# Six experts' weights loaded during the node update, and part of the routing's lane values and list placement made on ScalarE

## The chip, the cores and the metric

The kernel runs on one core of a Trainium2 chip. The metric is device time in microseconds for one execution, median of the runs; lower is better. The engines named here are TensorE (PE, and PEld for its weight loads), VectorE (DVE), ScalarE (ACT), GpSimd (POOL) and SyncE (SP), which here only issues transfers. The 16 DMA engines of the core carry them out.

## The reference

A graph attention layer is followed by a feed-forward layer with eight experts, on 6250 nodes of 512 features and 100,000 edges. Cut to what matters:

```python
x = x + gnn(layernorm(x), src, dst, ...)             # attention per destination node, 8 heads of 64
xf = layernorm(x)
topk_logits, topk_idx = top_k(xf @ Wr + br, 1)       # one expert of 8 for each node
gates = softmax(topk_logits, axis=1)                 # of one value: 1
for e in range(8):
    h = relu(xf @ W1[e] + b1[e])                     # 512 -> 256
    oe = h @ W2[e] + b2[e]                           # 256 -> 512
    out = out + where(topk_idx == e, gate * oe, 0)
x = x + out
```

All eight experts' weights are 8 x (512 x 256 + 256 x 512) f32 values, 8.4 MB; the biases, spread over 128 partitions, are another 3 MB in the on-chip memory.

## The kernel before, in words

The kernel has five phases, and at the end of each all engines meet: preparation (projections), messages, node update, routing, and the expert stage. Nodes are handled in 49 tiles of 128.

*Node update* (`node_update_phase`, L914). For each tile SyncE loads the summed messages (`upd_agg`, L950) and the input rows (`upd_xt`, L951), five tiles ahead of the step it is in, and stores the finished rows (`x_rows<-upd_row`, L955) of the tile before. The store waits until VectorE has normalised the tile. ScalarE divides the sums by the denominators, head by head (L1034, eight activations a tile), takes a square root (L1040) and copies the transposed tile out of PSUM (L1045). VectorE adds (L988), makes the mean and variance, normalises (L999) and keeps the routing logits (L1004). TensorE transposes (L1070) and multiplies by the routing matrix (L1077). Loads have a ring of eight buffers. Finished rows have a ring of four, so the addition L988 of tile i + 4 waits for the store of tile i. The helper `tiles` writes the first eight tiles out, runs a loop of four turns of eight tiles, and writes the last nine out.

*Routing* (`route_phase`, L1091). VectorE picks each node's expert, counts, and gives every node a slot in a list ordered by expert; the list is cut in 56 tiles of 128. A slot is a pair: the list tile (`tile_of`) and the row in it (`row_of`). The list itself is built by matmuls. For the 49 node tiles, in seven chunks of seven: `here` (L1192) compares the tile number with 0 to 55; `value` (L1194 and L1195) multiplies that by the lane number and by the number of the tile's first node; `place` (L1199) is a 0/1 matrix that compares the row with 0 to 127. TensorE sums place x value in PSUM (L1230). GpSimd makes `place` for chunks 4 and 6 (`ON_POOL`, L1144), VectorE for the other five. At the end VectorE makes the table of experts by list tile (L1202 to L1206) and turns the sums into node numbers (L1208 to L1212). ScalarE has no part in this phase. SyncE issues the bias and weight transfers for the expert stage at the beginning of it (L1133 to L1137), 18 in all, each of which adds 16 to the semaphore `f.loaded`.

*Expert stage* (`ffn_phase`). GpSimd gathers the rows of each list tile by node number (L1265), VectorE normalises them (L1287), TensorE transposes (L1355) and multiplies by the expert's weights (L1362, L1377). VectorE and TensorE wait for all 18 transfers of `f.loaded` before they begin.

A `Chain` (`link`) makes VectorE wait for its own last instruction before the next one. The order on each engine is the order in which the code is written.

Of the kernel before, what the change touches and what calls it, by code (L numbers as in the profile page):

```python
# [6 lines left out]
BF16 = mybir.dt.bfloat16  # L7
# [6 lines left out]
P = 128  # L14
N = 6250
E = 100000
D = 512
# [895 lines left out]

def node_update_phase(nc, c, x, sums, x1_rows, Wr, br):  # L914

    R = 8
    with ExitStack() as ctx:
# [25 lines left out]
        def _(sp):  # L943
# [9 lines left out]
            def store(i, r):  # L953
                sp.wait_ge(xn_ready, i + 1)
                sp.dma_start(x1_rows[bass.ds(i * P, P), :], row[:, r]).then_inc(row_out[r], 16)  # L955

            def step(i, r, k):
                if exists(i + 5):
                    load(i + 5, (r + 5) % R)
                if not isinstance(i, int) or i > 0:  # L960
                    store(i - 1, (r + 3) % 4)
# [129 lines left out]
def route_phase(nc, c, f, W1, b1, W2, b2):  # L1091
# [3 lines left out]
    NC = NT // C  # L1095
    ON_POOL = (4, 6)
    with ExitStack() as ctx:
# [19 lines left out]
        place = sb("place", [P, NT, P], BF16)  # L1117
        here = sb("here", [P, C, FT], BF16)
        value = sb("value", [P, NT, 2, FT], BF16)
# [7 lines left out]
        rows_known, valued, listed = sem("rows_known"), sem("valued"), sem("listed")  # L1127
        placed, placed_far = sem("placed"), sem("placed_far")
        block = ctx.enter_context(nc.Block())

        @block.sync
        def _(sp):
            sp.dma_start(f.b1b[:, :], b1.rearrange("(o e) n -> o (e n)", o=1).broadcast_to([P, NX * HID])).then_inc(f.loaded, 16)  # L1133
            sp.dma_start(f.b2b[:, :], b2.rearrange("(o e) n -> o (e n)", o=1).broadcast_to([P, NX * D])).then_inc(f.loaded, 16)
            for e in range(NX):
                sp.dma_start(f.w1[:, :, e * HID:(e + 1) * HID], W1[e].rearrange("(k p) n -> p k n", p=P)).then_inc(f.loaded, 16)
                sp.dma_start(f.w2[:, :, e * D:(e + 1) * D], W2[e].rearrange("(k p) n -> p k n", p=P)).then_inc(f.loaded, 16)  # L1137

        @block.gpsimd
        def _(pool):  # L1140
            pool.wait_ge(rows_known, 1)
            for ch in ON_POOL:
                for t in range(C * ch, C * ch + C):
                    ins = pool.tensor_scalar(place[:, t], c.lane[:, :], row_of[:, t:t + 1], None, ALU.is_equal)  # L1144
                ins.then_inc(placed_far, 1)

        @block.vector
        def _(dve):
# [41 lines left out]
            for ch in range(NC):  # L1190
                at = slice(C * ch, C * ch + C)
                link(dve.tensor_tensor(here[:, :, :], c.count[:, 0:FT].unsqueeze(1).broadcast_to([P, C, FT]),  # L1192
                                       tile_of[:, at].unsqueeze(2).broadcast_to([P, C, FT]), ALU.is_equal))
                dve.tensor_scalar(value[:, at, 0], here[:, :, :], lane1[:, 0:1], None, ALU.mult)  # L1194
                link(dve.tensor_tensor(value[:, at, 1], here[:, :, :], first_node[:, at].unsqueeze(2).broadcast_to([P, C, FT]),  # L1195
                                       ALU.mult))
                dve.engine_nop().then_inc(valued, 1)
                if ch not in ON_POOL:
                    dve.tensor_tensor(place[:, at], c.lane[:, :].unsqueeze(1).broadcast_to([P, C, P]),  # L1199
# [15 lines left out]
        def _(pe):  # L1215
# [3 lines left out]
            pe.matmul(ps_tot[:, :], c.ones16[:, :], flat, start=True, stop=True).then_inc(counted, 1)  # L1219
            near, far = 0, 0  # L1220
            for ch in range(NC):
                pe.wait_ge(valued, ch + 1)
                if ch in ON_POOL:
                    far += 1
# [234 lines left out]
def gnn_ffn(nc, x, src, dst, W_src, b_src, W_dst, b_dst, W_val, b_val, attn_l, attn_r, Wr, br, W1, b1, W2, b2, y):  # L1459
# [6 lines left out]
    with ExitStack() as ctx:  # L1466
# [5 lines left out]
        message_phase(nc, c, table, dst_rows, sums)  # L1472
        node_update_phase(nc, c, x, sums, x1_rows, Wr, br)
        f = FfnWeights(nc, ctx)
        route_phase(nc, c, f, W1, b1, W2, b2)
        ffn_phase(nc, c, f, x1_rows, y)
# [21 lines left out]
```

## Time and profile before

| | before |
|---|---|
| median of 3 runs | 1759.82 us (1759.77 to 1760.47) |
| the profiled execution | 1756.76 us |
| its span | 1754.5 us |
| PE busy | 1475.3 us (84%) |
| DVE busy | 1288.4 us (73%) |
| ACT busy | 531.8 us (30%) |
| POOL busy | 959.5 us (55%) |
| moved by DMA | 374.15 MB, mean 213 GB/s |

The span is the part of the profiled execution that the profile covers. Busy time is the time in which an engine has an instruction in work; the shares are means over phases of very different kind. On the time axis the preparation ends near 180 us, the messages near 1316 us, the node update at 1464 us and the routing at 1496 us; the rest is the expert stage. "DMA share" is the busy time of packets over 16 engines; it can pass 1, because packets of one engine can overlap a little.

### The profile page before, as it was taken

Reading aid. Unit: us, or ns where it says so; the run is one execution under the profiler, and the core shown is the slowest. Engines: PE = TensorE matmul, PEld = TensorE weight load, DVE = VectorE, ACT = ScalarE, POOL = GpSimd, SP = SyncE. Lnnn points to the kernel's source line nnn. Section 1 sums busy time; section 2 is a strip of 40 time slices with the busy share of each in tenths; the row PEclk is TensorE's granted clock in tenths of the full one; section 3 lists DMA queues with packets and bytes.
Section 4 is the critical chain, followed back from the end, with each engine's and each line's share of the span. In section 5 each row is a group of like instructions: output and inputs, shape, how many; then the busy total and the mean of one; then the engine's idle time right before and its main releaser. Section 6 shows DMA issues by size and latency. Waiting matters only on the chain. (4 is left out here: it accounts for less than half of the span.)

```text
span 1754.5 us, 40495 instructions
## 1 busy us (share of the span) xinstructions
PE 1475.3 (84%) x8584; PEld 1199.5 (68%) x8585; DVE 1288.4 (73%) x3475; ACT 531.8 (30%) x2033; POOL 959.5 (55%) x1087
## 2 busy tenths in 40 slices
PE   2999949888898888888888878988886994799996
PEld 2888837667676677767667667766676994566664
DVE  5756658888787788878878778788767998455553
ACT  0231112222222222222223223333228992122221
POOL 0300037777777777777777777777740003444442
PEclk9999978999999899989999999999895555899998
DMA  5443348777888888888888888888859987433331
GB/s 165 149 133 133 133 148 246 239 236 241 242 244 247 243 249 243 245 248 250 254 256 255 247 254 254 269 254 261 253 160 287 288 276 259 147 123 119 122 117 41
DMA packets 136684, 374.15 MB, mean 213 GB/s; under 512 B 23344, under 2 KB 27442, under 8 KB 136204
## 3 DMA queue, kind: packets, MB, share of 16 engines
q0 software_dynamic: 75968, 250.03, 47.9%
q1 hardware_dynamic: 53036, 95.10, 16.4%
q10 hardware_dynamic: 7488, 27.27, 4.5%
q14 instruction: 170, 1.39, 0.2%
q8 instruction: 22, 0.36, 0.1%
HBM read 320.29 MB, written 54.70 MB: 214 GB/s over the span
## 5 line engine op out<-in xcount | busy, mean ns | idle before, releaser
L567 POOL DMA_INDIRECT msg_rows<-node_table,msg_index x832 | 796.6, 957 | 237.8 <-issue 222.9
L838 PE MATMUL msg_ps_sum<-msg_message,msg_hot 128*128 128x260 f32 x3328 | 835.7, 405 | 35.1 <-DVE msg_message L626 29.5
L838 PEld LDWEIGHTS msg_ps_sum<-msg_message,msg_hot 128*128 128x128 f32 x3328 | 645.4, 200 | 140.9 <-issue 40.1
L626 DVE TENSOR_TENSOR msg_message<-msg_rows,msg_ps_chain 128x2048 f32<-128x2048 f32 x208 | 473.1, 2274 | 0.2 <-issue 0.2
L740 ACT COPY msg_stage<-logit 128x48 bf16 x832 | 190.6, 231 | 169.6 <-issue 101.6
L823 PEld LDWEIGHTS msg_ps_chain<-msg_stage,msg_hotT 128*128 128x128 bf16 x2496 | 86.6, 96 | 172.5 <-issue 144.7
L823 PE MATMUL msg_ps_chain<-msg_stage,msg_hotT 128*128 128x16 bf16 x2496 | 93.5, 170 | 120.5 <-ACT msg_stage L740 106.0
L608 DVE TENSOR_SCALAR msg_hot<-lane,step_dst 128x128 f32<-128x128 f32 x832 | 186.5, 294 | 0.0
L438 PE MATMUL prp_ps_v<-proj,prp_xT 128*128 128x264 f32 x784 | 183.9, 388 | 0.0
L746 ACT ACTIVATE msg_ps_chain<-msg_z 128x32 f32<-128x32 f32 x208 | 41.8, 201 | 464.2 <-DVE msg_z L620 338.6
L438 PEld LDWEIGHTS prp_ps_v<-proj,prp_xT 128*128 128x128 f32 x784 | 146.4, 192 | 22.8
L617 DVE TENSOR_TENSOR msg_z<-msg_rows,msg_ps_chain 128x32 f32<-128x32 f32 x208 | 38.1, 183 | 138.5 <-issue 96.8
L1272 POOL DMA_INDIRECT out<-ffn_yo,nodes x56 | 56.8, 1014 | 118.2 <-DVE ffn_yo L1300 115.9
L1144 POOL TENSOR_SCALAR rou_place<-lane,rou_row_of 128x128 bf16<-128x128 f32 x14 | 15.6, 1133 | 180.6 <-DVE rou_row_of L1187 180.6
L1362 PE MATMUL ffn_ps_h<-w,ffn_xT 128*128 x448 | 107.2, 382 | 4.0 <-ACT ffn_xT L1332 3.4
L1377 PE MATMUL ffn_ps_y<-w,ffn_hT 128*128 x224 | 105.4, 593 | 0.6 <-ACT ffn_hT L1337 0.6
L1034 ACT ACTIVATE upd_rst<-upd_agg,upd_den 128x64 f32<-128x64 f32 x392 | 98.8, 337 | 8.7 <-DVE upd_den L981 8.7
L1299 DVE TENSOR_TENSOR ffn_yo<-ffn_ps_y,b2b 128x512 f32<-128x512 f32 x56 | 38.7, 692 | 74.4 <-PE ffn_ps_y L1377 74.4
L1362 PEld LDWEIGHTS ffn_ps_h<-w,ffn_xT 128*128 128x128 f32 x448 | 81.1, 191 | 14.4 <-issue 5.4
L1077 PEld LDWEIGHTS upd_ps_r<-upd_wr,upd_xT 128*128 128x128 f32 x392 | 89.6, 334 | 0.0
L558 POOL MEMSET msg_junk<- 1x9 f32 x1 | 0.1, 98 | 156.8 <-POOLq L125 156.8
L1077 PE MATMUL upd_ps_r<-upd_wr,upd_xT 128*128 128x8 f32 x392 | 84.0, 344 | 0.0
(187 smaller groups left out, 1312.3 us busy)
## 6 DMA issues: line engine op xcount, KB each, us to landing
msg_dst_wide<-dst_rows ACTq DMA_DIRECT2D x52, 512.0 KB
msg_rows<-node_table,msg_index POOLq DMA_INDIRECT x832
node_table<-prp_row SPq DMA_DIRECT2D x49, 260.0 KB, 2.0
sums<-msg_out SPq DMA_DIRECT2D x49, 260.0 KB
upd_agg<-sums SPq DMA_DIRECT2D x49, 260.0 KB, 3.6
x_rows<-upd_row SPq DMA_DIRECT2D x49, 257.0 KB, 3.7
prp_xt<-in_x SPq DMA_DIRECT2D x48, 256.0 KB, 2.7
upd_xt<-in_x SPq DMA_DIRECT2D x48, 256.0 KB, 4.4
```

The source lines that it names most:

```text
L438: ins = pe.matmul(ps_v[s][:, half, 0:PROJ // 2], xT[:, s, k * P:(k + 1) * P], w.proj[:, k, half * (PROJ // 2):(half + 1) * (PROJ // 2)], s ...
L567: pool.indirect_dma_start(out=rows[:, r, j], out_offset=None, in_=table, in_offset=bass.IndirectOffsetOnAxis(ap=index[:, r, j:j + 1], axis ...
L608: ins = dve.tensor_scalar(hot[:, q, j], c.lane[:, :], c.step_dst[:, bass.ds(g * G + j, 1)], None, ALU.is_equal)
L626: dve.tensor_tensor(message[:, b, :, 0:D].rearrange("p g (h f) -> p g h f", h=H), rows[:, q, :, 0:D].rearrange("p g (h f) -> p g h f", h=H ...
L740: ins = act.copy(stage[:, b, j].rearrange("p a l -> p (a l)"), c.logit3[:, bass.ds(at, 6 * H)])
L823: ins = pe.matmul(ps_er[e][:, j], hotT[:, e, j], stage[:, b, j, part], start=part == 0, stop=part == 2)
L838: ins = pe.matmul(ps_sum[:, half * BANK:][:, bass.ds(at, SUM // 2)], hot[:, q, j], message[:, q % 2, j, half * (SUM // 2):(half + 1) * (SU ...
L1034: ins = act.activation(rst[:, s, h * HD:(h + 1) * HD], agg[:, r, h * HD:(h + 1) * HD], ACT.Identity, scale=den[:, s, h:h + 1])
L1077: ins = pe.matmul(ps_r[s][:, :], xT[:, s, k * P:(k + 1) * P], wr[:, k], start=k == 0, stop=k == KC - 1)
L1272: pool.indirect_dma_start(out=y, out_offset=bass.IndirectOffsetOnAxis(ap=c.nodes[:, t:t + 1], axis=0), in_=yo[:, t % 2], in_offset=None, b ...
L1362: ins = pe.matmul(ps_h[:, s], xT[:, s, k * P:(k + 1) * P], f.w1[:, k, bass.ds(e * HID, HID)], start=k == 0, stop=k == KC - 1)
L1377: ins = pe.matmul(ps_y[s][:, :], hT[:, s, k * P:(k + 1) * P], f.w2[:, k, bass.ds(e * D, D)], start=k == 0, stop=k == HC - 1)
```

## The change

Twelve of the sixteen weight transfers are issued in the node update: at the third and seventh of each eight tiles SyncE issues W1 or W2 of one expert, for experts 0 to 5. The routing still issues the biases and experts 6 and 7. The weights' buffers are therefore set aside before the node update.

In the routing ScalarE makes the lane half of `value` for all seven chunks (an activation `Identity` with the lane number as scale) and `place` for chunks 4 and 6: seven activations `Square` of (lane - row), one for each node tile, and one `Relu` of (1 - square) over all seven, which is 1 where lane and row agree and 0 elsewhere. GpSimd makes `place` for chunk 5 only. `here` now has a buffer of its own for each chunk. VectorE no longer waits between the second half of `value` and `place`.

```diff
-def node_update_phase(nc, c, x, sums, x1_rows, Wr, br):
+def node_update_phase(nc, c, f, x, sums, x1_rows, Wr, br, W1, W2):
...
+            def load_first(e):
+                sp.dma_start(f.w1[:, :, bass.ds(e * HID, HID)], W1[bass.ds(e, 1)].rearrange("o (k p) n -> p (o k) n", p=P)).then_inc(f.loaded, 16)
+
+            def load_second(e):
+                sp.dma_start(f.w2[:, :, bass.ds(e * D, D)], W2[bass.ds(e, 1)].rearrange("o (k p) n -> p (o k) n", p=P)).then_inc(f.loaded, 16)
+
             def step(i, r, k):
                 if exists(i + 5):
                     load(i + 5, (r + 5) % R)
+                if r == 2:
+                    load_first(k)
+                if r == 6:
+                    load_second(k)
                 if not isinstance(i, int) or i > 0:
                     store(i - 1, (r + 3) % 4)
...
-    ON_POOL = (4, 6)
+    ON_POOL, ON_ACT = (5,), (4, 6)
...
-            for e in range(NX):
+            for e in range(NT // 8, NX):
                 sp.dma_start(f.w1[:, :, e * HID:(e + 1) * HID], W1[e].rearrange("(k p) n -> p k n", p=P)).then_inc(f.loaded, 16)
                 sp.dma_start(f.w2[:, :, e * D:(e + 1) * D], W2[e].rearrange("(k p) n -> p k n", p=P)).then_inc(f.loaded, 16)
...
+        @block.scalar
+        def _(act):
+            def value_lanes(ch):
+                at = slice(C * ch, C * ch + C)
+                act.wait_ge(here_ready, ch + 1)
+                act.activation(value[:, at, 0], here[:, at], ACT.Identity, scale=lane1[:, 0:1]).then_inc(lanes_valued, 1)
+
+            def place_chunk(ch, n):
+                for j in range(C):
+                    t = C * ch + j
+                    act.activation(square[:, j], c.lane[:, :], ACT.Square, bias=away[:, t:t + 1]).then_inc(squared, 1)
+                act.wait_ge(squared, C * (n + 1))
+                act.activation(place[:, C * ch:C * ch + C], square[:, :, :], ACT.Relu, bias=c.ones[:, 0:1],
+                               scale=-1.0).then_inc(placed_act, 1)
+                act.wait_ge(placed_act, n + 1)
+
+            value_lanes(0)
+            act.wait_ge(away_ready, 1)
+            place_chunk(ON_ACT[0], 0)
+            for ch in range(1, 4):
+                value_lanes(ch)
+            place_chunk(ON_ACT[1], 1)
+            for ch in range(4, NC):
+                value_lanes(ch)
...
-                link(dve.tensor_tensor(here[:, :, :], c.count[:, 0:FT].unsqueeze(1).broadcast_to([P, C, FT]),
-                                       tile_of[:, at].unsqueeze(2).broadcast_to([P, C, FT]), ALU.is_equal))
-                dve.tensor_scalar(value[:, at, 0], here[:, :, :], lane1[:, 0:1], None, ALU.mult)
-                link(dve.tensor_tensor(value[:, at, 1], here[:, :, :], first_node[:, at].unsqueeze(2).broadcast_to([P, C, FT]),
-                                       ALU.mult))
-                dve.engine_nop().then_inc(valued, 1)
-                if ch not in ON_POOL:
+                dve.tensor_tensor(here[:, at], c.count[:, 0:FT].unsqueeze(1).broadcast_to([P, C, FT]),
+                                  tile_of[:, at].unsqueeze(2).broadcast_to([P, C, FT]), ALU.is_equal).then_inc(here_ready, 1)
+                if ch == 0:
+                    dve.wait_ge(rows_known, 1)
+                    dve.tensor_scalar(away[:, :], row_of[:, :], -1.0, None, ALU.mult).then_inc(away_ready, 1)
+                dve.wait_ge(here_ready, ch + 1)
+                dve.tensor_tensor(value[:, at, 1], here[:, at], first_node[:, at].unsqueeze(2).broadcast_to([P, C, FT]),
+                                  ALU.mult).then_inc(valued, 1)
+                if ch not in ON_POOL + ON_ACT:
...
                 pe.wait_ge(valued, ch + 1)
-                if ch in ON_POOL:
+                pe.wait_ge(lanes_valued, ch + 1)
+                if ch in ON_ACT:
+                    on_act += 1
+                    pe.wait_ge(placed_act, on_act)
+                elif ch in ON_POOL:
                     far += 1
                     pe.wait_ge(placed_far, far)
...
-        node_update_phase(nc, c, x, sums, x1_rows, Wr, br)
         f = FfnWeights(nc, ctx)
+        node_update_phase(nc, c, f, x, sums, x1_rows, Wr, br, W1, W2)
         route_phase(nc, c, f, W1, b1, W2, b2)
```

SyncE in the node update before, from the loads of tile 7 on; `w` is the weights' buffer, and the semaphore in brackets is what an instruction waits for:

```order
L950 DMA upd_agg<-sums 128x520
L951 DMA upd_xt<-in_x 128x512
L955 DMA x_rows<-upd_row 128x514 [waits upd_xn_ready]
L950 DMA upd_agg<-sums 128x520 [waits upd_added]
L951 DMA upd_xt<-in_x 128x512
L955 DMA x_rows<-upd_row 128x514 [waits upd_xn_ready]
```

The same place in the changed kernel:

```order
L950 DMA upd_agg<-sums 128x520
L951 DMA upd_xt<-in_x 128x512
L958 DMA w<-in_L_ffn_W 128x4x256
L955 DMA x_rows<-upd_row 128x514 [waits upd_xn_ready]
L950 DMA upd_agg<-sums 128x520 [waits upd_added]
```

W1 of an expert stands between the loads and the store and waits for nothing; W2 stands four tiles on in the same way.

VectorE in the routing before, one chunk whose placement it makes and the beginning of the next (`rou_` is the prefix of the routing's tiles):

```order
L1192 TENSOR_TENSOR rou_here<-count,rou_tile_of 128x392
L1194 TENSOR_SCALAR rou_value<-rou_here,rou_lane 128x7x56 [waits rou_ordered]
L1195 TENSOR_TENSOR rou_value<-rou_here,rou_first_node 128x7x56
L1197 ISA [waits rou_ordered]
L1199 TENSOR_TENSOR rou_place<-lane,rou_row_of 128x896
L1192 TENSOR_TENSOR rou_here<-count,rou_tile_of 128x392
```

VectorE in the changed kernel, from the last chunk whose placement it makes (chunk 3) to the end of chunk 5:

```order
L1230 TENSOR_TENSOR rou_here<-count,rou_tile_of 128x392
L1236 TENSOR_TENSOR rou_value<-rou_here,rou_first_node 128x7x56 [waits rou_here_ready]
L1239 TENSOR_TENSOR rou_place<-lane,rou_row_of 128x896
L1230 TENSOR_TENSOR rou_here<-count,rou_tile_of 128x392
L1236 TENSOR_TENSOR rou_value<-rou_here,rou_first_node 128x7x56 [waits rou_here_ready]
L1230 TENSOR_TENSOR rou_here<-count,rou_tile_of 128x392
```

The lane half of `value` and the wait behind its second half are gone; chunks 4 to 6 have no placement here.

ScalarE before, from the last square root of the node update to the expert stage:

```order
L1040 ACTIVATE upd_std<-upd_row,eps 128x1 [waits upd_moments]
L1045 COPY upd_xT<-upd_ps_t 128x512 [waits upd_routed,upd_transposed] x2
L917 UNCONDITIONAL_BRANCH
L1327 UNCONDITIONAL_BRANCH [waits barrier_Pool_Activation_PE_DVE_SP_release]
L1332 COPY ffn_xT<-ffn_ps_x 128x512 [waits ffn_x_turned] x2
```

ScalarE in the changed kernel's routing:

```order
L1165 ACTIVATE rou_value<-rou_here,rou_lane 128x7x56 [waits rou_here_ready]
L1170 ACTIVATE rou_square<-lane,rou_away 128x128 [waits rou_away_ready]
L1170 ACTIVATE rou_square<-lane,rou_away 128x128 x6
L1172 ACTIVATE rou_place<-rou_square,ones 128x896 [waits rou_squared]
L1165 ACTIVATE rou_value<-rou_here,rou_lane 128x7x56 [waits rou_here_ready,rou_placed_act]
L1165 ACTIVATE rou_value<-rou_here,rou_lane 128x7x56 [waits rou_here_ready] x2
L1170 ACTIVATE rou_square<-lane,rou_away 128x128 x7
```

A second Relu and the lane values of chunks 4, 5 and 6 follow. There is no load of an activation table among them.

## Rows read from the trace of the kernel before

**Rows 1.** Busy time by stage: stretch, its length, each engine, PEclk, DMA share, GB/s.

```profile
1328.00:1442.00 114.00, 107.67 (x493) 103.54 (x493) 105.21 (x370) 111.97 (x418) 0.00 (x0) 0.50 0.95 290
1464.00:1497.00 33.00, 6.56 (x51) 4.33 (x51) 28.89 (x73) 0.00 (x0) 15.64 (x14) 0.50 0.98 350
```

**Rows 2.** Chain of waits, 1496 to 1504 us: start, length, what.

```profile
1497.17 1.05 POOL ffn_rows L1265
...
1498.52 3.53 DMA ffn_rows<-x_rows,nodes
```

**Rows 3.** Timeline of the routing: start, length, engine, line, operation.

```profile
1476.88 15.64 POOL L1144 TENSOR_SCALAR rou_place<-lane,rou_row_of 128x128 bf16<-128x128 f32 x14 [180.59 <-DVE rou_row_of L1187]
1476.96 0.70 DVE L1192 TENSOR_TENSOR rou_here<-count,rou_tile_of 128x392 bf16<-128x392 f32 x1
...
1479.69 0.55 DVE L1192 TENSOR_TENSOR rou_here<-count,rou_tile_of 128x392 bf16<-128x392 f32 x1
...
1480.28 0.42 DVE L1194 TENSOR_SCALAR rou_value<-rou_here,rou_lane 128x392 bf16<-128x392 bf16 x1
1480.61 0.56 DVE L1195 TENSOR_TENSOR rou_value<-rou_here,rou_first_node 128x392 bf16<-128x392 bf16 x1
...
1481.21 1.13 DVE L1199 TENSOR_TENSOR rou_place<-lane,rou_row_of 128x896 bf16<-128x896 f32 x1
1482.27 0.56 DVE L1192 TENSOR_TENSOR rou_here<-count,rou_tile_of 128x392 bf16<-128x392 f32 x1
...
1493.10 0.61 DVE L1202 TENSOR_TENSOR rou_reached<-count,rou_cum 1x448 f32<-1x448 f32 x1
...
1493.17 0.83 PE L1230 MATMUL rou_ps_list<-rou_value,rou_place 128*128 128x112 bf16 x7 [0.56 <-DVEq L1197]
...
1494.81 0.22 DVE L1208 COPY rou_listed_f<-rou_ps_list 128x56 f32<-128x56 f32 x1
```

**Rows 4.** ScalarE: groups by shape (busy us, mean ns), one stretch of the timeline.

```profile
L1034 ACT ACTIVATE upd_rst<-upd_agg,upd_den 128x64 f32<-128x64 f32 x392 | 98.8, 337 | 8.7 <-DVE upd_den L981 8.7
L390 ACT ACTIVATE prp_step_rows<-prp_edge_rows,prp_block_start 128x128 f32<-128x128 int32 x7 | 2.2, 389 | 0.0
L396 ACT COPY step_dst<-prp_ps_e 128x128 f32<-128x128 f32 x7 | 1.6, 269 | 5.2 <-PE prp_ps_e L458 5.2
L417 ACT CAST prp_dst<-prp_step_rows 128x896 bf16<-128x896 f32 x1 | 0.9, 939 | 0.0
...
1442.62 2.02 ACT L1034 ACTIVATE upd_rst<-upd_agg,upd_den 128x64 f32<-128x64 f32 x8
```

**Rows 5.** Transfers by line: count, size, median us to landing; SyncE's last weight issue.

```profile
upd_xt<-in_x SPq DMA_DIRECT2D x48, 256.0 KB, 4.4
w<-in_L_ffn_W SPq DMA_DIRECT2D x16, 512.0 KB, 10.6
ffn_rows<-x_rows,nodes POOLq DMA_INDIRECT x56, 3.3
...
1486.83 1.97 SPq L1137 DMA_DIRECT2D w<-in_L_ffn_W  x1
```

**Rows 6.** Timeline of the node update, SyncE's issues and one VectorE addition.

```profile
1372.44 0.33 SPq L951 DMA_DIRECT2D upd_xt<-in_x  x1
...
1394.57 0.33 SPq L951 DMA_DIRECT2D upd_xt<-in_x  x1
...
1440.35 0.34 SPq L955 DMA_DIRECT2D x_rows<-upd_row  x1
...
1448.34 0.68 DVE L988 TENSOR_TENSOR upd_row<-upd_xt,upd_rst 128x512 f32<-128x512 f32 x1
```

**Rows 7.** SyncE's queue: packets, MB, share; 1340 to 1440, then 1470 to 1490.

```profile
q1 hardware_dynamic: 15738, 28.84, 94.5%
...
q1 hardware_dynamic: 4850, 7.42, 104.3%
```

**Rows 8.** Instructions by tile, the stores `x_rows<-upd_row`, 1345 to 1367 us.

```profile
DMA to landing us min/median/max: 3.4/3.7/4.1
```

More of the change, by code:

```diff
@@ L1117, in route_phase @@
         place = sb("place", [P, NT, P], BF16)
-        here = sb("here", [P, C, FT], BF16)
+        here = sb("here", [P, NT, FT], BF16)
+        away = sb("away", [P, NT])
+        square = sb("square", [P, C, P])
         value = sb("value", [P, NT, 2, FT], BF16)
@@ L1127, in route_phase @@
         rows_known, valued, listed = sem("rows_known"), sem("valued"), sem("listed")
-        placed, placed_far = sem("placed"), sem("placed_far")
+        placed, placed_far, placed_act = sem("placed"), sem("placed_far"), sem("placed_act")
+        here_ready, lanes_valued, away_ready, squared = sem("here_ready"), sem("lanes_valued"), sem("away_ready"), sem("squared")
         block = ctx.enter_context(nc.Block())
@@ L1219, in _ @@
             pe.matmul(ps_tot[:, :], c.ones16[:, :], flat, start=True, stop=True).then_inc(counted, 1)
-            near, far = 0, 0
+            near, far, on_act = 0, 0, 0
             for ch in range(NC):
                 pe.wait_ge(valued, ch + 1)
-                if ch in ON_POOL:
+                pe.wait_ge(lanes_valued, ch + 1)
[3 more added lines that the diff above has]
+                elif ch in ON_POOL:
                     far += 1
```

## The prediction

> **What bounds the kernel now.** I read the busy time by stage first. The change touches two stages that follow each other: the node update (about 1316 to 1464 us) and the routing (1464 to 1496 us). In the node update ScalarE is busy 111.97 of 114 us [rows 1], so ScalarE sets its pace; the DMA engines stand at a share of 0.95 beside it, which is the number to keep in mind. In the routing ScalarE does nothing, VectorE is busy 28.9 of 33 us, TensorE 6.6, and the DMA share is 0.98 [rows 1], most of it the expert weights.
>
> Next the chain of waits around the start of the expert stage: it comes from GpSimd's first gathers, through the second gather's transfer, to VectorE and TensorE [rows 2]. The gathers need the finished node list, so the last VectorE instruction of the routing is what the expert stage starts from. From there TensorE has work without a gap that matters, so a microsecond won at the end of the routing is a microsecond of the kernel.
>
> Then the timeline of the routing [rows 3]. Seven chunks of the list follow each other on VectorE: from 1476.96 (first L1192) to 1493.10 (L1202), 16.14 us. The reader is to see that an instruction starts as soon as the one before it has ended or a little earlier, and that TensorE (last seven matmuls at 1493.17, 0.83 us) and GpSimd (its 14 placements take 15.64 us) are never late. VectorE alone is the bound.
>
> **The change part by part.** *VectorE.* A chunk whose placement VectorE makes takes 1482.27 - 1479.69 = 2.58 us: 0.59 from L1192 to L1194, 0.33 to L1195, 0.60 to L1199, 1.06 to the next L1192 [rows 3]. L1194 goes to ScalarE (-0.33), and the placement no longer waits for L1195 to be finished: started 0.08 early as L1195 is now behind L1194, and without the 0.04 of the wait, it costs 0.48 in place of 0.60. New chunk: 0.59 + 0.48 + 1.06 = 2.13. Four chunks are of this kind (five before); the three others take 0.59 + 0.48 = 1.07. With the new `away` (49 elements, 0.17 like its neighbours) and 0.15 for the first, longer L1192: 4 x 2.13 + 3 x 1.07 + 0.32 = 12.05 us, so L1202 starts at 1489.0 in place of 1493.10. The expert table behind it takes 1494.81 - 1493.10 = 1.71, to 1490.7: VectorE by itself would win 4.1 us.
>
> *ScalarE.* No row shows `Square` of a 128 x 128 tile, but one shows an activation of that shape with a per-partition operand: 389 ns; without such an operand it is 269, and a cast of 896 elements to bf16 without one 939 [rows 4]. Eight in a row of 337 ns take 2.02 us, so each starts 0.24 after the one before, 0.10 before that one ends. Seven squares: 6 x 0.29 + 0.39 = 2.14; the Relu of 896 elements 0.94 to 1.06, taken as 1.06 because it has such an operand; a wait of 0.04 before it: 3.24 us for a chunk. Lane values of 392 elements, between 389 and 1060 ns by size: 0.62, or 0.52 apart.
> Now the order in time. Lane values 0 start with the first `here` (1477.7), chunk 4's placement ends at 1481.5, lane values 1 and 2 end at 1482.7 behind it, lane values 3 wait for VectorE's fourth `here` (1484.1) and end at 1484.8. Chunk 6's placement ends at 1487.9, lane values 4, 5, 6 at 1488.6, 1489.1, 1489.6. The wait is new for TensorE: it cannot take chunk 4 before 1488.6, then has three chunks of 0.83, to 1491.1. With the semaphore's way VectorE copies the list at 1491.2 in place of 1494.81: **-3.6 us**. So ScalarE, not VectorE, is last by half a microsecond.
> Bounds: if activations did not overlap at all, the second placement ends at 1488.6, the list is at 1491.8, and 3.0 are won; if ScalarE is faster than I take it, VectorE's 4.1 is the end. GpSimd keeps one chunk, seven of the 1.13 us operations, ready at 1484.8: hidden by nearly four microseconds.
>
> I weighed the Trainium skill here, ScalarE: Activation LUTs, section What ACT_TABLE_LOAD costs: it gives 280 ns plus 0.833 ns an element with a per-partition operand, which is 387 ns for the squares (the row says 389), 1026 for the Relu and 607 for the lane values. By that the placement is 3.2 us and the sum is the same.
>
> *The gathers.* The second took 3.53 us [rows 2] while weights had just drained; the median of all 56 is 3.3 [rows 5]. Nothing else uses the queues then: **-0.2 us**. It cannot be the weights that hold the expert stage afterwards: behind the two bias transfers only four remain, while before the last was issued at 1486.83 and one takes 10.6 us to land [rows 5], so to about 1497.4. That is why this half has to come with the other: with all sixteen still in the routing, a list at 1491 would have met weights at 1497.
>
> *Node update.* SyncE issues twelve transfers more, one every fourth tile, right behind the loads of tile i+5 and ahead of the store of tile i-1. For that store SyncE waits on VectorE anyway, so the issue itself costs nothing. What counts is the DMA engines' time. One turn of the loop of eight tiles takes 1394.57 - 1372.44 = 22.13 us [rows 6], so four tiles 11.06. Their own traffic takes 94.5% of it [rows 7]: 10.45. A weight transfer is 0.524 MB; the weights alone moved 7.42 MB in 20 us at a share of 104.3% [rows 7], 371 GB/s, which makes 1.41 us at that share or 1.47 at a share of one. Together 11.92 in 11.06: a share of 1.08, which is more than the 1.04 that a full queue showed. If 1.04 is the limit, four tiles need 11.43, 0.37 too much; over eleven groups a backlog of 4.1 us grows up. The first that a backlog reaches is VectorE's wait for a store: the store issued at 1440.35 is wanted at 1448.34 by the addition four tiles on [rows 6], 8.0 us later, and lands after 3.7 [rows 8]. That is a reserve of 4.3 us, which just holds a mean backlog of 4.1 but not quite the weight transfer that stands in front of the last stores. Loads have more: they are issued five tiles ahead and land after 4.4 us [rows 5]. Bounds: nothing (the queue takes it all), and, at a limit of one, 0.86 x 11 = 9.5, less 4.3: 5.2. I take **+0.5 us**, near the end that the 104.3% row supports.
>
> A rule of the Trainium skill speaks for the lower end: DMA: Bandwidth & Descriptors, section Where 436 GB/s comes from, says that between HBM and SBUF the HBM side binds, at about 358 GB/s. The traffic here would be (3.19 + 0.52) MB in 11.06 us, 336 GB/s, under that line, and the sum would be -3.8. The trace agrees only in part, since it shows 371 GB/s, above the rule's figure, for pure loads, and only 288 at a share of 0.945 for loads mixed with stores.
>
> **Sum.** -3.6 - 0.2 + 0.5 = -3.3 us. Against the profiled execution's own 1756.76 us (its span of 1754.5 and 2.3 around it) that is 1753.5. The runs' median is 1759.82, 3.06 above that execution, so the forecast for the median is 1756.5.
>
> **The rivals.**
> *The queue takes the weights whole.* For it: the loads alone reach 371 GB/s, and SyncE has idle time to issue them. Against it: the share of 0.95 in the mixed traffic. Time: -3.8, 1756.0, up to -4.3 with VectorE as the end: 1755.5.
> *The node update stretches.* The limit is a share of one, the reserve goes early and VectorE then waits for stores at L988's place, ScalarE behind it. For it: 306 GB/s is all that the mixed traffic makes of a full share (288 / 0.945). Against: full queues have shown 1.04. Time: +5.2 - 3.8 = +1.4, 1761.2.
> *Slower: the reserve is no help.* The same mechanism, but the store behind a weight transfer lands later than 8.0 us from its issue almost from the start, because it queues behind 1.4 us of weights and the loads. Then the whole 9.5 us is paid in the node update: 9.5 - 3.8 = +5.7, 1765.5. It decides from the point where a store's time to landing passes 8.0 us; 3.7 + 1.4 = 5.1 without a backlog speaks against.
> *ScalarE is later than I think.* If squares and Relu took twice as long (6.5 us a chunk), the first placement would end at 1484.7, the second at 1492.8, and the list be ready at 1496.0, 1.2 later than now: +1.2 - 0.2 = +1.0, 1760.8. The rows of the same shapes speak against it.
>
> **How the numbers follow.** A difference of 0.2% (3.5 us) is about what a measurement of this kernel can tell from no change: faster means below 1756.3, slower above 1763.3. Chances: the forecast 0.43, the queue takes all 0.30, the node update stretches 0.13, slower 0.09, ScalarE late 0.05. The forecast's own range is 1755.9 to 1757.6, so it lies on the edge and gives about 0.13 to faster; with most of the second case that makes faster 0.42, same 0.48, slower 0.10. The range takes in the second case and the third's bound: 1755.0 to 1761.3.
>
> **What would show it.** The first `here` to the start of `reached` is 12.05 us; `Square` takes 0.39 us each and the ScalarE placement 3.2; the last seven matmuls end near 1491.1 on the old time axis, about 2.1 us after VectorE is through with the chunks; the gathers start 3.6 us earlier behind the routing's start. In the node update the loop's turn stays within 0.1 of 22.13 us, the DMA share is at or above 1.0, and stores land later with each turn, to 7 or 8 us. It is wrong if VectorE's waits for stores add up to over a microsecond, if landing times stay near 4 us (then the queue had room), if a table load stands in the routing, or if TensorE waits for ScalarE beyond chunk 4's start.

## The result, and the profile after

| | before | changed |
|---|---|---|
| median of 15 runs each | 1760.47 us (1756.87 to 1763.21) | 1755.02 us (1752.84 to 1758.83) |
| ratio to before, 95% interval | | 0.9971 (0.9963 to 0.9979) |
| the profiled execution | 1756.76 us | 1757.21 us |
| its span | 1754.5 us | 1755.2 us |

The changed kernel is faster, by 5.1 us with an interval of 3.7 to 6.5. The forecast was 3.3 us faster. Two later series of the same program gave 0.9983 (0.9974 to 0.9993) and 0.9985 (0.9974 to 0.9996), 3.0 and 2.6 us. The medians themselves differ by 5.5, 3.7 and 3.6 us in the three series. So the first series is at the far end of three that overlap, and the profile has to say how much was won.

The two profiled executions can't be compared by their ends: the changed one is even 0.7 us longer, because its node update begins 2.6 us later, at the end of two phases whose code is the same. So I cut them at the same instructions. The node update runs from SyncE's first issue (`upd_wr`) to the first VectorE instruction of the routing (`rou_zeros`), the routing from there to the copy of the list sums (`rou_listed_f`), and the expert stage from the first gather to the end of the span.

| profiled execution | node update | routing to the copy | first gather to first normalise | first gather to the end |
|---|---|---|---|---|
| before | 147.64 | 30.63 | 3.60 | 257.3 |
| changed | 148.16 | 26.92 | 3.51 | 258.6 |

The routing is 3.71 us shorter, the node update 0.52 longer, the first normalise comes 0.1 us sooner behind its gather. The last column is dealt with at the end; it is the clock.

The changed routing, in the timeline (start, length, engine, line, operation). It answers to [rows 3]:

```profile
1467.30 0.10 DVE L1189 MEMSET rou_zeros<- 128x49 f32 x1 [0.36 <-PEq L917]
...
1480.09 0.70 DVE L1230 TENSOR_TENSOR rou_here<-count,rou_tile_of 128x392 bf16<-128x392 f32 x1
...
1481.35 2.14 ACT L1170 ACTIVATE rou_square<-lane,rou_away 128x128 f32<-128x128 f32 x7
...
1482.38 0.64 DVE L1230 TENSOR_TENSOR rou_here<-count,rou_tile_of 128x392 bf16<-128x392 f32 x1
...
1483.06 0.62 DVE L1236 TENSOR_TENSOR rou_value<-rou_here,rou_first_node 128x392 bf16<-128x392 bf16 x1
1483.52 1.04 ACT L1172 ACTIVATE rou_place<-rou_square,ones 128x896 bf16<-128x896 f32 x1
1483.60 1.08 DVE L1239 TENSOR_TENSOR rou_place<-lane,rou_row_of 128x896 bf16<-128x896 f32 x1
1484.60 1.31 ACT L1165 ACTIVATE rou_value<-rou_here,rou_lane 128x392 bf16<-128x392 bf16 x2
1484.60 0.65 DVE L1230 TENSOR_TENSOR rou_here<-count,rou_tile_of 128x392 bf16<-128x392 f32 x1
...
1487.50 0.62 ACT L1165 ACTIVATE rou_value<-rou_here,rou_lane 128x392 bf16<-128x392 bf16 x1 [1.60 <-DVE rou_here L1230]
...
1490.20 1.04 ACT L1172 ACTIVATE rou_place<-rou_square,ones 128x896 bf16<-128x896 f32 x1
...
1491.28 1.65 ACT L1165 ACTIVATE rou_value<-rou_here,rou_lane 128x392 bf16<-128x392 bf16 x3
...
1492.00 2.12 PE L1274 MATMUL rou_ps_list<-rou_value,rou_place 128*128 128x112 bf16 x21 [1.96 <-DVE rou_value L1236]
1492.23 0.61 DVE L1242 TENSOR_TENSOR rou_reached<-count,rou_cum 1x448 f32<-1x448 f32 x1
...
1494.22 0.22 DVE L1248 COPY rou_listed_f<-rou_ps_list 128x56 f32<-128x56 f32 x1 [0.32 <-PE rou_ps_list L1274]
```

From the first `here` to `reached` are 12.14 us (forecast 12.05, before 16.14). The bottom of the fence is the reading that matters: ScalarE's second Relu ends at 1491.24, then its three lane values, and TensorE, which had waited 1.96 us, does three chunks of seven matmuls in one go. VectorE is through with the expert table first and waits 0.32 us. The wait of TensorE is put down to VectorE's `value`, but for chunk 4, which TensorE takes next, that was made long before; the first of the three lane values, begun at 1491.28, is what TensorE starts behind.

ScalarE's new operations, grouped by shape (busy us, mean ns), which answer to [rows 4]:

```profile
L1170 ACT ACTIVATE rou_square<-lane,rou_away 128x128 f32<-128x128 f32 x14 | 4.3, 386 | 0.0
L1165 ACT ACTIVATE rou_value<-rou_here,rou_lane 128x392 bf16<-128x392 bf16 x7 | 4.1, 617 | 18.4 <-DVE rou_here L1230 18.3
L1172 ACT ACTIVATE rou_place<-rou_square,ones 128x896 bf16<-128x896 f32 x2 | 2.1, 1041 | 0.1
```

Now the node update of the changed kernel: the stretch that answers to the first of [rows 1], SyncE's queue from 1340 to 1440 us (packets, MB, share) as in [rows 7], VectorE's only wait for a store, and the stores' time to landing from 1320 to 1465 us:

```profile
1328.00:1442.00 114.00, 105.14 (x481) 101.11 (x482) 105.18 (x371) 112.00 (x415) 0.00 (x0) 0.50 1.01 337
...
q1 hardware_dynamic: 19306, 33.74, 100.4%
...
DVE upd_row L998 <- DMA x_rows<-upd_row: 0.4, 1, 0.4
...
DMA to landing us min/median/max: 2.8/5.0/8.4
```

ScalarE is as busy as before (112.00 against 111.97 of 114 us). The queue carries 33.74 MB in 100 us in place of 28.84, and its share rose only from 94.5% to 100.4%. VectorE waited once for a store, 0.4 us. One turn of the loop takes 22.14 us (22.13 before, [rows 6]).

### The profile page after: what moved, and what is told of

Its sections match the earlier page's. It is cut to its first block and busy times, and to the rows that moved or that the text cites. A ratio compares the mean times of both kernels' runs of the same rounds, so it can differ in the third digit from the quotient of the medians.

```text
span 1755.2 us, 40515 instructions
## 1 busy us (share of the span) xinstructions
PE 1472.0 (84%) x8584; PEld 1198.1 (68%) x8585; DVE 1285.2 (73%) x3468; ACT 542.1 (31%) x2056; POOL 949.4 (54%) x1080
## 5 line engine op out<-in xcount | busy, mean ns | idle before, releaser
L1157 POOL TENSOR_SCALAR rou_place<-lane,rou_row_of 128x128 bf16<-128x128 f32 x7 | 7.3, 1053 | 183.7 <-DVE rou_row_of L1225 183.7
```

## The experiments

Ten more runs were made. Two of them, `e0_after` and `e10_after_again`, are the changed kernel once more; the other eight are kernels of their own. The cuts of their profiled executions, made as above:

| kernel | node update | routing to the copy | gather to normalise | gather to the end | ratio to before (95%) |
|---|---|---|---|---|---|
| e0_after | 148.11 | 26.92 | 3.55 | 258.9 | 0.9983 (0.9974 to 0.9993) |
| e1_weights_only | 147.67 | 30.63 | 3.63 | 258.8 | 1.0008 (0.9996 to 1.0019) |
| e2_routing_only | 147.75 | 26.92 | 5.38 | 260.0 | 0.9985 (0.9976 to 0.9994) |
| e3_double | 151.75 | 26.92 | 3.52 | 258.8 | 1.0003 (0.9991 to 1.0014) |
| e4_triple | 164.73 | 26.92 | 3.50 | 257.6 | one run, 1772.53 us |
| e5_split_last | 147.62 | 26.91 | 3.56 | 257.6 | one run, 1756.34 us |
| e7_lanes_only | 147.69 | 28.32 | 3.52 | 258.5 | one run, 1757.59 us |
| e8_double_squares | 147.99 | 29.12 | 3.53 | 257.9 | one run, 1756.11 us |
| e9_best | 147.60 | 26.63 | 3.53 | 258.7 | 0.9976 (0.9966 to 0.9985) |
| e10_after_again | 147.64 | 26.93 | 3.60 | 257.7 | 0.9985 (0.9974 to 0.9996) |

Beside the four single runs, the kernel before took 1761.18 us. Each row of cuts is one profiled execution.

**The changed kernel and its two halves.** `e0_after` is the changed kernel.

> The changed kernel itself, beside its two halves. Theory A (the gain is the routing's alone): ratio to before 0.9979, which is -3.7 us, with the node update 0.5 us longer. Theory B (something outside the routing got faster as well): 0.9971 or lower, -5 us, with a node update or expert stage that is shorter in its profile too.

`e1_weights_only` has the node update of the changed kernel and the routing of before; `e2_routing_only` the other way round:

```diff
-                if r == 2:
-                    load_first(k)
-                if r == 6:
-                    load_second(k)
...
-            for e in range(NT // 8, NX):
+            for e in range(NX):
```

> Only the twelve transfers are moved to the node update; VectorE, GpSimd and ScalarE work in the routing as before. Theory A: no gain by itself: node update +0.5 us, routing 30.6 us from its first VectorE instruction to the copy of the list as before, gathers 0.2 us faster; in all within 0.5 us of before. Theory B: the moved transfers win something in the routing or the expert stage, and this kernel is 1 to 2 us faster than before.

> Only the routing's change; all sixteen weight transfers are issued in the routing as before. Theory A: the list is ready 3.7 us earlier, but the last weights land about 33 us after the routing's start, which now is later than the first gather, so VectorE waits for the weights and 0.5 to 1.5 us of the 3.7 are lost: -2.2 to -3.2 us. Rival (the weights never held anything up): the full -3.7 us, and the first normalisation is released by the gather.

The weights alone win nothing (1.0008, with an interval that includes 1): the routing takes 30.63 us as before, and the gathers are no faster, 3.63. Theory A stands, less its 0.2 us for the gathers; the interval of `e0_after`, 0.9974 to 0.9993, leaves out the 0.9971 of theory B, and no part of the profile outside the routing is shorter. The routing alone brings the list 3.71 us forward and loses 1.8 us of it at once, in its chain of waits (start, length, what):

```profile
1494.50 5.29 DMA ffn_rows<-x_rows,nodes
...
1499.88 0.56 DVE ffn_xn L1327
```

From the first gather's issue to VectorE's first normalise are 5.38 us, against 3.5 to 3.6 in every kernel with the weights moved, and 3.60 before. The gathers themselves are late: the first lands 5.29 us after its issue, the second, issued 1.35 us later, after 4.6 us, the next two after 4.0 and 3.7; in the changed kernel the first two land after 3.4 to 3.6. The last weight transfer is issued at 1488.09 and lands 11.0 us later, at 1499.1. So the weights were down 0.7 us before the first gather (1499.79), and what VectorE waited for was a gather that shared the queue with them. Had the gather come in its usual 3.5 us, at 1498.0, the weights would have held the stage until 1499.1 by themselves. So the weights in the routing cost 1.8 us, more than the 0.5 to 1.5 I had expected: about 1.1 as a wait that would have come in any case, the rest as a slower gather. The two ratios, 0.9983 and 0.9985, can't tell the kernels apart; the cuts can.

**How much the queue takes.** Each of the twelve transfers was issued a second and a third time into spare buffers (`n` is 1 and 2; the wait is for the spare buffer's last use, eight tiles ago):

```diff
+            def again(e, s):
+                for j in range(n):
+                    q = n * s + j
+                    wait(sp, spare_in[q], 16 * e)
...
                 if r == 2:
                     load_first(k)
+                    again(k, 0)
                 if r == 6:
                     load_second(k)
+                    again(k, 1)
```

> The changed kernel, and each of the twelve transfers of the node update is issued a second time into a spare buffer, so 24 in all; the copies are used by nothing. Four tiles then need 3.17 + 1.05 MB in 11.06 us, 381 GB/s. The prediction's theory (mixed traffic costs 10.45 us of packet time for four tiles, weights 1.47 each, limit a share of 1.04): 13.4 / 1.04 = 12.9 us for four tiles, 1.8 too much, 20 us over eleven groups less the 4.3 of reserve: +16 us. Rival (the share of 0.945 before was not a full queue, and the queue takes up to about 385 GB/s of any mix): 0 to +3 us, with stores landing a little later than 5 us.

> The changed kernel with every weight transfer of the node update issued three times, 36 in all, the copies unused. If the DMA engines take 379 to 385 GB/s of this mix at most, as the doubled kernel's 379 at a share of 1.06 suggests, four tiles of 3.17 + 1.57 MB need 12.3 to 12.5 us in place of 11.06: the node update is 10 to 12 us longer than before (14 to 16 for eleven groups, less the 4 us that stores can be late), at 379 to 385 GB/s. Rival (the doubled kernel lost its 4 us to single late stores and the rate can still rise): under 7 us longer, over 390 GB/s.

Twelve more transfers lengthened the node update by 4.1 us, not 16. Twelve further ones lengthened it by another 13.0, to 17.1 over before, more than the 10 to 12 I then expected; why it is more than that no run shows. The doubled kernel, 1345 to 1440 us, its waits for stores, and the longest of them:

```profile
1345.00:1440.00 95.00, 89.66 (x411) 86.48 (x412) 87.59 (x310) 92.03 (x342) 0.00 (x0) 0.50 1.06 379
...
DVE upd_row L1013 <- DMA x_rows<-upd_row: 3.3, 5, 2.0
...
1456.96 0.69 DVE L1013 TENSOR_TENSOR upd_row<-upd_xt,upd_rst 128x512 f32<-128x512 f32 x1 [1.98 <-DMA x_rows<-upd_row]
```

Only 1.0 of the 3.3 us falls before 1445 us. The longest, 1.98, belongs to a store at the end of the phase that lands after 10.4 us; it is the one that the next experiment is about.

The tripled one, the same stretch, its waits, and its stores' time to landing from 1320 to 1485 us:

```profile
1345.00:1440.00 95.00, 80.39 (x371) 77.58 (x369) 78.87 (x278) 82.50 (x307) 0.00 (x0) 0.50 1.06 386
...
DVE upd_row L1013 <- DMA x_rows<-upd_row: 14.2, 12, 2.4
...
DMA to landing us min/median/max: 2.8/8.1/10.4
```

The share is 1.06 in both and the rate nearly the same, 379 and 386 GB/s: this is where this mixed traffic ends. In the tripled kernel half of the stores land later than the reserve of 8.0 us [rows 6], and VectorE's twelve waits for them make up 14.2 of the 17.1 us. So the mechanism of the forecast exists, the store that VectorE needs lands too late, but it begins near 380 GB/s, and the changed kernel asks for 337. There it isn't in a backlog at all: from 1320 to 1445 us its stores land after a median of 5.6, 4.9, 5.3, 4.9, 4.5 and 5.4 us in six successive stretches (22 us each, but 25 the first and 12 the last). The same stretches of the tripled kernel show 7.8 to 8.4, which is the reserve used up, and those of the doubled 6.2 to 7.5. A backlog that grew would show in the changed kernel as a row that rises towards 8. The theory that the queue is full at 306 GB/s for each full share, which had forecast 16 us for the doubled kernel, falls.

**Where the half microsecond is from.** Without a backlog, something else delayed the one store that VectorE waited for. In the changed kernel, the queue around it, and VectorE's addition four tiles on:

```profile
1443.85 0.38 SPq L951 DMA_DIRECT2D upd_xt<-in_x  x1
1445.68 5.73 SPq L955 DMA_DIRECT2D x_rows<-upd_row  x3
...
1454.15 0.69 DVE L998 TENSOR_TENSOR upd_row<-upd_xt,upd_rst 128x512 f32<-128x512 f32 x1 [0.39 <-DMA x_rows<-upd_row]
```

The load at 1443.85 is the last one, of 106 rows in place of 128. The store at 1445.68 is the first behind it and lands 8.4 us later, the longest of all. So I split that load into 96 and 10 rows and changed nothing else:

```diff
-                sp.dma_start(xt[0:n, r], x[bass.ds(i * P, n), :]).then_inc(tile_in[r], 16)
+                if n < P:
+                    sp.dma_start(xt[0:96, r], x[bass.ds(i * P, 96), :]).then_inc(tile_in[r], 16)
+                    sp.dma_start(xt[96:n, r], x[bass.ds(i * P + 96, n - 96), :]).then_inc(tile_in[r], 16)
+                else:
+                    sp.dma_start(xt[:, r], x[bass.ds(i * P, P), :]).then_inc(tile_in[r], 16)
```

> The changed kernel with the last tile's input load of 106 rows issued as two transfers, of 96 and of 10 rows. Theory C: a load of 106 partitions is carried by few DMA engines, and the store issued behind it has to wait for those; that, not a backlog from the weights, makes the one store land after 8.4 us that VectorE waited 0.4 us for. Expected: no store over 6.5 us, no wait of VectorE for a store, node update 147.7 us in place of 148.1. Rival (the backlog of the weight transfers): the long store stays at 8 us and so does the wait.

The stores issued from 1440 to 1452 us of this kernel, time to landing:

```profile
DMA to landing us min/median/max: 3.0/4.8/5.1
```

All stores of this stretch now land after at most 5.1 us, the one behind the split load included; VectorE waits for none, and the node update takes 147.62. In the eight profiled executions with the load unsplit and no extra traffic the same store lands after 7.6 to 8.4 us, the kernel before included (7.7), and whether it costs anything goes by that alone: the node update is 147.6 to 147.75 us where it lands after 8.0 or less, and 147.99 to 148.16 where it lands after 8.3 or more. The same program shows both (148.16, 148.11 and 147.64). So the extra 0.5 us is a store that was nearly late before, not a full queue. The three late ones are all among the six executions with moved weights, and the two without them show 7.7 and 8.0, so that the weights in front add some tenths to it isn't excluded.

The DMA engines' busy tenths from 1440 to 1452 us, in forty slices, show what the load does, first the changed kernel, then the one with the split load:

```profile
DMA  9999999998997999979999999996232992111112
```

```profile
DMA  9999999999999899979999999999997659940000
```

At the end of the first row the engines work at a tenth, with 41 to 55 GB/s, from 1450.2 to 1451.7 us; in the second nothing is left to move from 1450.8 on. The kernel before shows the same: a share of 0.13 and 49 GB/s from 1445 to 1446 us. The Trainium skill, DMA: Bandwidth & Descriptors, section Why a DMA increments its semaphore by 16 and not by 1, says that a transfer is spread over the largest number of engines up to 16 that divides the slowest dimension of both its sides; for 106 rows that would be two, for 96 sixteen. The trace agrees as far as it goes: two of sixteen engines, always busy, would be a share of 0.125. Which engines worked no row here names.

**Which part of the routing's change wins.** `e7_lanes_only` gives ScalarE the lane values alone; the placements of chunks 4 and 6 go back to GpSimd, as before the change.

```diff
-    ON_POOL, ON_ACT = (5,), (4, 6)
+    ON_POOL, ON_ACT = (4, 6), ()
```

> The changed kernel, but ScalarE makes only the lane values; chunks 4 and 6 are placed by GpSimd as before and chunk 5 by VectorE. By the prediction's steps VectorE needs 5 x 2.15 + 2 x 1.08 + 0.3 = 13.2 us from the first here to reached, 1.1 more than the changed kernel, and the list is copied about 0.7 us later than there (from the routing's start: 27.6 us, against 26.9 and 30.6 before), since VectorE is the last again; GpSimd's 14 placements, ready 15.0 us after their start, would make TensorE's chunk 6 as late as 15.9, which is the rival: then the list is copied at 28.8 or later.

Its timeline at the end of the chunks:

```profile
1478.97 14.56 POOL L1157 TENSOR_SCALAR rou_place<-lane,rou_row_of 128x128 bf16<-128x128 f32 x14 [182.14 <-DVE rou_row_of L1219]
...
1492.53 0.61 DVE L1236 TENSOR_TENSOR rou_reached<-count,rou_cum 1x448 f32<-1x448 f32 x1
...
1493.67 0.81 PE L1268 MATMUL rou_ps_list<-rou_value,rou_place 128*128 128x112 bf16 x7 [1.33 <-POOL rou_place L1157]
...
1494.59 0.22 DVE L1242 COPY rou_listed_f<-rou_ps_list 128x56 f32<-128x56 f32 x1 [0.39 <-PE rou_ps_list L1268]
```

The copy comes at 28.32 us, between the two expectations (27.6, and 28.8 or more). The lane values alone win 2.3 of the 3.7 us. Two things keep the rest. VectorE now makes chunk 5's placement too: from the first `here` (1479.05) to `reached` are 13.48 us, 1.34 more than in the changed kernel. And GpSimd is a little in the way: its fourteen placements end at 1493.53, TensorE has waited 1.33 us for them, and VectorE, through with its table first, waits 0.39 us for the list, hardly more than the 0.32 of the changed kernel. In [rows 3] GpSimd's placements end at 1492.52 and TensorE's last matmuls begin at 1493.17, so they were covered by only 0.6 us, and that cover was VectorE's slower chain. The other 1.4 us are what the move of the placements wins, nearly all of it as work that VectorE is spared.

`e8_double_squares` issues each square twice, the first time into a buffer that nobody reads:

```diff
+                    act.activation(square2[:, j], c.lane[:, :], ACT.Square, bias=away[:, t:t + 1])
                     act.activation(square[:, j], c.lane[:, :], ACT.Square, bias=away[:, t:t + 1]).then_inc(squared, 1)
```

> The changed kernel with every Square made twice (the second into a buffer that nothing reads). If ScalarE is the last in the routing, as the prediction has it, each placement grows by 2.05 us, the second one ends 3.5 us later, and the list is copied 3 to 3.5 us later: 30 to 30.4 us from the routing's start. Rival (TensorE or VectorE is the last and ScalarE has room): under 1.5 us later.

```profile
1489.84 1.04 ACT L1174 ACTIVATE rou_place<-rou_square,ones 128x896 bf16<-128x896 f32 x1
...
1490.91 1.65 ACT L1166 ACTIVATE rou_value<-rou_here,rou_lane 128x392 bf16<-128x392 bf16 x3
...
1491.63 2.12 PE L1276 MATMUL rou_ps_list<-rou_value,rou_place 128*128 128x112 bf16 x21 [4.17 <-issue]
...
1493.86 0.22 DVE L1250 COPY rou_listed_f<-rou_ps_list 128x56 f32<-128x56 f32 x1 [2.53 <-PE rou_ps_list L1276]
```

In that timeline VectorE now waits 2.53 us for the list, against 0.32, and the copy is 2.20 us later. ScalarE is what TensorE and the list wait for, as the forecast had it; with room on ScalarE less than 1.5 us would have come, as the expectation says. I had expected 3 to 3.5, because each placement grows by seven squares, 0.29 us apart, 2.0 us, and I let too little of the first one's growth vanish. It goes mostly into slack: in the changed kernel ScalarE waits 1.60 us for VectorE's fourth `here` (at 1487.50 in the first fence), and in this one it doesn't wait there.

**A better version.** `e9_best` splits the last load and puts ScalarE's lane values between the squares and the Relu, where it otherwise waits 0.03 us for the last square, so that fewer are left behind the second placement:

```diff
-            place_chunk(ON_ACT[0], 0)
-            for ch in range(1, 4):
+            place_chunk(ON_ACT[0], 0, (1,))
+            for ch in range(2, 4):
                 value_lanes(ch)
-            place_chunk(ON_ACT[1], 1)
-            for ch in range(4, NC):
-                value_lanes(ch)
+            place_chunk(ON_ACT[1], 1, (4, 5))
+            value_lanes(6)
```

> The changed kernel with the last input load split as before (96 and 10 rows), and with ScalarE's lane values of chunk 1 made ahead of the first Relu and those of chunks 4 and 5 ahead of the second, so that TensorE can take chunks 4 and 5 while the Relu runs. Expected from the runs so far: node update 147.6 us as in the split kernel, 0.5 less than the changed kernel; VectorE becomes the last in the routing again, so the list is copied 0.3 us earlier (26.6 us from the routing's start): 0.8 us in all, ratio to before 0.9975 or a little lower. Rival (ScalarE's lane values now wait for VectorE's here of chunk 5 and make the Relu later): no gain in the routing or a small loss.

Its neighbour in the same series, on the same chip, is the changed kernel:

> The changed kernel once more, as the neighbour of the version above, and to narrow its own ratio: 0.9976 to 0.9982 if the difference from before is the 3.7 us of the routing less 0.5 of the node update; 0.9971 or lower if more than that was won.

```profile
1491.61 0.81 PE L1279 MATMUL rou_ps_list<-rou_value,rou_place 128*128 128x112 bf16 x7 [0.73 <-ACT rou_value L1169]
...
1492.57 0.22 DVE L1253 COPY rou_listed_f<-rou_ps_list 128x56 f32<-128x56 f32 x1
```

No wait stands behind the copy any more: VectorE's chain, 12.14 us as before, is the last again, and the list is there when it wants it. The copy is at 26.63 us, 0.29 sooner, the node update at 147.60. The medians are 1753.55 and 1754.63 us, against 1758.22 before, the ratios 0.9976 (0.9966 to 0.9985) and 0.9985 (0.9974 to 0.9996). Those intervals overlap, so that it is faster rests on the cuts, not on the times: 0.3 us against this neighbour, up to 0.8 against the executions with the late store. The interval of `e10_after_again` holds the 0.9976 to 0.9982 expected of the routing's 3.7 us, and leaves out 0.9971.

## Why the prediction was right or wrong

*VectorE's chain: right.* 12.14 us for 12.05. In the first fence a chunk with its placement takes 2.22 us (from the `here` at 1482.38 to that at 1484.60) where 2.13 was forecast, in steps of 0.68, 0.54 and 1.00 for my 0.59, 0.48 and 1.06: both shorter instructions came out a little slower, the step behind the placement a little faster. The first chunk, summed as 2.45 with its two extras, took 2.29, so that the total is nearer than its parts.

*ScalarE's operations and its being last: right.* Squares 386 ns (389), Relu 1041 (1060), lane values 617 (620). The list came 3.71 us sooner for 3.6, bound by ScalarE, as the doubled squares show. Two small errors cancel in it: the second Relu ended 0.2 us later behind the first `here` than forecast, and the last three chunks took TensorE 2.12 us for 3 x 0.83.

*GpSimd hidden: right here, narrower than it looked.* With one chunk it is (the seven placements end at 1487.29, the chunk's `value` at 1491.23). With two, in `e7_lanes_only`, it is not, by 0.4 us.

*The weights have to go with it: right, and worth more.* Left in the routing they take back 1.8 of the 3.7 us. The forecast had a list that meets weights still on their way; they were, until 1499.1, but the gather that shared the queue with them came later still.

*The gathers, -0.2: mis-sized.* The first normalise comes behind its gather after 3.51, 3.55 and 3.60 us in three executions, for 3.60 before: nothing to 0.1 us won where 0.2 was forecast. The term compared one gather with the median of 56.

*The node update, +0.5: the size came out, the step failed.* I read a packet share of 94.5% as a queue that is 94.5% full, added the weights' share of a pure-load stretch to make 1.08, and held 1.04 for the limit. Measured: a share of 1.00 at 337 GB/s, no backlog, and a limit of about 380 GB/s that the doubled and tripled traffic reach at 1.06. The share rose by six points for 17% more bytes; a megabyte of this traffic took 52 us of packet time before and 48 in the changed kernel (share x 16 x 100 us over the MB moved). Of the signs, "stores land later with each turn, to 7 or 8 us" did not occur. Landing times did not stay near 4 us either: they rose by 1.3 to a median of 5.0, and stayed there, which is the 3.7 + 1.4 = 5.1 that the prediction itself names as the time without a backlog. The half microsecond that came belongs to one store behind the 106-row load, and only in some executions; that it agrees with the +0.5, which was a choice between two bounds, is luck. The rivals "the node update stretches" and "slower" rested on the same limit, and went with it; "the queue takes the weights whole" had the right queue. The line of about 358 GB/s that the prediction cites from the Trainium skill (DMA: Bandwidth & Descriptors, Where 436 GB/s comes from) pointed the right way, no backlog at 337. As a limit the measurements don't bear it out: both runs with added traffic carried more, 379 and 386.

*The sum.* -3.3 us forecast. The cuts give -3.7 in the routing, 0 or +0.5 in the node update, 0 to -0.1 behind: -3.3 to -3.8. The three series gave -5.1, -3.0 and -2.6. Only the near end of the first one's interval, 3.7, meets what the cuts explain. The forecast of 1756.5 us for the median was 1.5 above the measured one; the median of before in that series was itself 0.65 us above the one I started from. What the other 1.4 us of the 5.1 are, no run here settles: the node update begins anywhere from 1316.5 to 1319.8 us in the twelve profiled executions, behind phases whose code is the same in all.

## What to carry to other kernels

A packet-time share near 1 is not a full queue: see whether landing times rise from turn to turn, and what rate the queue reaches under more load, before a limit is drawn. When a phase is shortened, transfers that end in it have to move out first, and what was hidden behind the old bound (GpSimd here) has to be looked at again. A last transfer of fewer rows than the others (106 here) can delay the one behind it, and it is cheap to split.

## What was unexpected of the hardware

The same traffic has no fixed price in packet time. SyncE's queue in the node update: 288 GB/s at 0.945, 337 at 1.00, 379 and 386 at 1.06.

The last load, of 106 rows: the store behind it lands after 7.6 to 8.4 us, and after 4.8 and 5.0 in the two kernels with the load in two pieces (`e5_split_last`, `e9_best`).

TensorE's clock at the start of the expert stage. From the first gather to the end the executions take 257.3 to 258.9 us (but for `e2_routing_only` with its late gather), and the changed kernel alone 258.6, 258.9 and 257.7, with the same instructions. The chain of waits has the first eight matmuls of the stage, before and then changed:

```profile
1503.80 2.23 PE ffn_ps_h L1362 x8
```

```profile
1503.29 3.33 PE ffn_ps_h L1406 x8
```

They take 1.1 us longer in the second. The two microseconds from 1504 in both, before first (the granted clock is third from the end):

```profile
1504.00:1506.00 2.00, 2.00 (x8) 1.36 (x6) 0.00 (x0) 0.42 (x1) 1.70 (x2) 0.84 0.72 181
```

```profile
1504.00:1506.00 2.00, 2.00 (x6) 1.64 (x5) 0.00 (x0) 0.00 (x0) 1.39 (x3) 0.50 0.76 185
```

The granted clock is 0.84 on average in the one, still at 0.50 (1.2 GHz) in the other, though TensorE is busy in all of both. The new routing isn't the cause: with the routing of before (`e1_weights_only`) it is 258.8 too. These eight matmuls take 3.33, 3.46 and 2.42 us in three executions of the changed kernel, and from 2.23 to 3.46 in the eleven that the range above covers, and the last column of the table less this block is the same in all of them to 0.4 us (255.1 to 255.4). So this block is what makes the expert stage longer, and most of it is scatter between executions; with one profile of the kernel before, a few tenths of it could still be the change's. Together with the 2.6 us by which the node update began later, it is why the profiled execution of the faster kernel ended later.
